# The second edge sort of a two-block graph network: ScalarE copies one operand of each compare into PSUM

### What is the reference?

```python
h = (x_flat @ W_gat).reshape(M, HEADS, NUM_EXPERTS)
a_src = (h * att_src).sum(-1);  a_dst = (h * att_dst).sum(-1)
e = leaky_relu(a_src[src] + a_dst[dst], negative_slope=0.2)
e_max = segment_max(e, dst);    ee = exp(e - e_max[dst])
alpha = ee / (segment_sum(ee, dst)[dst] + 1e-16)
agg = segment_sum(h[src] * alpha[:, :, None], dst)
scores = layernorm(agg + b_gat).mean(over heads)
topk_s, topk_i = top_k(scores, 2);  w = softmax(topk_s)
for ei in range(4):
    g = where(topk_i == ei, w, 0).sum(-1)
    out += g * (gelu(x @ W1[ei] + b1[ei]) @ W2[ei] + b2[ei])
```

### What was edited?

`attention` now allots the four banks of the tiles as one tensor `wide` of 128 x 2,048 numbers and cuts `seam`, `adm`, `low` and `wP` out of it, one bank each as before. The sort of attention 0 gets `wide` as `upper`. There, ScalarE copies the upper operand of each pair into `wide` (`lift`, 354 copies), and both compares of the pair read it there; the lower operand and the results stay in SBUF. A new semaphore `raised` counts the copies, and VectorE waits for it ahead of each pair. The first pair (d = 0) of a step uses two banks and the second (d = 1) the other two; a wide pair uses all four. The first sort of the program and attention 1 don't get `upper`.

```diff
+    def raised_as(self,view,d):
+        n=int(np.prod(view.shape[1:]))
+        flat=self.upper[:,d*1024:d*1024+n]
...
         def order(a,b,low,high,falls=False,into=None):
-            V.tensor_tensor(low_to,low(a),high(a),ALU.max if falls else ALU.min).then_inc(cmpd,1)
-            V.tensor_tensor(high_to,low(a),high(a),ALU.min if falls else ALU.max).then_inc(cmpd,1)
+            upper=high(a)
+            if self.upper is not None:
+                dve.wait_ge(self.raised,n[0]//2+1)
+                upper=self.raised_as(upper,int(falls))
+            V.tensor_tensor(low_to,low(a),upper,ALU.max if falls else ALU.min).then_inc(cmpd,1)
+            V.tensor_tensor(high_to,low(a),upper,ALU.min if falls else ALU.max).then_inc(cmpd,1)
...
     def scalar(self,act):
+        def lift(view,after,d=0):
+            if after: act.wait_ge(cmpd,after)
+            nc.scalar.copy(self.raised_as(view,d),view).then_inc(self.raised,1)
+            n[0]+=2
+        if self.upper is not None:
+            for k in range(1,BITS):
+                for j in range(k-1,-1,-1):
+                    before=n[0]
+                    for d in range(2):
+                        lift(part_of(keys[at][:,:],{membit(k):d,membit(j):1}),before if j==k-1 else before-2+2*d,d)
+            for j in range(BITS-1,-1,-1):
+                lift(part_of(keys[at][:,:],{membit(j):1}),n[0])
...
         for k in self.MERGES:
-            for h in range(2): lay(h,1-cur,flip)
-            for h in range(2): lay(h,1-cur)
+            for bits,flipped in ((range(k-BITS-1,-1,-1),flip),(range(10,6,-1),None)):
+                for h in range(2): lay(h,1-cur,flipped)
+                if self.upper is not None:
+                    for h in range(2):
+                        for s,m in enumerate(bits): lift(part_of(half(keys[(1-cur+s)%2],h),{m:1},BITS-1),n[0])
...
-            seam=r.pb("seam",[P,2,C])
+            wide=r.pb("wide",[P,4*T])
+            order=beside(Room(nc,ctx,tag+"s"),wide) if beside else None
+            seam=wide[:,0:2*C].rearrange("p (a c) -> p a c",a=2)
+            adm=wide[:,1*T:2*T].rearrange("p (c h) -> p c h",h=4)
```

More of the change, by code:

```diff
@@ L224, with __init__ @@
     PRE=sum(4*k for k in range(1,BITS))+2*BITS
-    def __init__(self, nc, r, edges, src_dram, dst_dram, keep):
+    def __init__(self, nc, r, edges, src_dram, dst_dram, keep, upper=None):
         self.nc,self.edges,self.src_dram,self.dst_dram,self.keep=nc,edges,src_dram,dst_dram,keep
+        self.upper,self.raised=upper,r.sem("raised")
         self.ei=r.sb("ei",[P,2,COLS],i32)
@@ L260, in ops_before @@
     def ops_before(self,k): return self.PRE+sum(sum(self.merge_ops(m)) for m in range(BITS+1,k))
+    def raised_as(self,view,d):
+        n=int(np.prod(view.shape[1:]))
+        names=[f"d{k}" for k in range(len(view.shape)-1)]
+        flat=self.upper[:,d*1024:d*1024+n]
+        if len(names)==1: return flat
+        return flat.rearrange("p ("+" ".join(names)+") -> p "+" ".join(names),**dict(zip(names,view.shape[1:])))
     def sync(self,sp):
@@ L427, in scalar @@
     def scalar(self,act):
-        nc,keys,turn=self.nc,self.keys,self.turn
+        nc,keys,turn,cmpd,half=self.nc,self.keys,self.turn,self.cmpd,self.half
         act.wait_ge(self.ready,1)
+        n=[0]
+        def lift(view,after,d=0):
[3 more added lines that the diff above has]
+        if self.upper is not None:
+            at=0
+            for k in range(1,BITS):
[3 more added lines that the diff above has]
+                        lift(part_of(keys[at][:,:],{membit(k):d,membit(j):1}),before if j==k-1 else before-2+2*d,d)
+                    at=1-at
+            for j in range(BITS-1,-1,-1):
+                lift(part_of(keys[at][:,:],{membit(j):1}),n[0])
+                at=1-at
         cur=(sum(range(1,BITS))+BITS)%2
@@ L453, in scalar @@
             else: flip=[(0,q,2*q,1.0),(q,q,2*q,-1.0)]
-            for h in range(2): lay(h,1-cur,flip)
-            cur=(cur+1+k-BITS)%2
-            for h in range(2): lay(h,1-cur)
-            cur=(cur+1+4+1+7)%2
+            for bits,flipped in ((range(k-BITS-1,-1,-1),flip),(range(10,6,-1),None)):
[3 more added lines that the diff above has]
+                        for s,m in enumerate(bits): lift(part_of(half(keys[(1-cur+s)%2],h),{m:1},BITS-1),n[0])
+                cur=(cur+1+len(bits))%2
+            if self.upper is not None:
+                if k<BITS+LOGP:
+                    lift(half(keys[cur],1),n[0])
+                    for h in range(2):
+                        for s,m in enumerate(range(6,-1,-1)): lift(part_of(half(keys[(cur+1+s)%2],h),{m:1},BITS-1),n[0])
+                else:
+                    lift(part_of(keys[cur][:,:],{BITS-1:1}).rearrange("p (a c) -> p a c",c=P),n[0])
+                    for s,m in enumerate(range(6,-1,-1)): lift(part_of(keys[(cur+1+s)%2][:,:],{m:1}),n[0])
+            cur=(cur+1+7)%2
+        if self.upper is not None: assert n[0]==self.ops_before(BITS+LOGP+1)
         act.wait_ge(self.lists,1)
@@ L1039, in attention @@
             r=Room(nc,ctx,tag+"1")
-            order=beside(Room(nc,ctx,tag+"s")) if beside else None
+            wide=r.pb("wide",[P,4*T])
+            order=beside(Room(nc,ctx,tag+"s"),wide) if beside else None
             g=Gather(nc,r,src,table,rows_d)
@@ L1049, in attention @@
             d=r.sb("d",[P,C,4])
-            seam=r.pb("seam",[P,2,C])
+            seam=wide[:,0:2*C].rearrange("p (a c) -> p a c",a=2)
             cont,brk=seam[:,0,:],seam[:,1,:]
-            adm=r.pb("adm",[P,C,4])
-            low=r.pb("low",[P,C,4])
-            wP=r.pb("wP",[P,C,4])
+            adm=wide[:,1*T:2*T].rearrange("p (c h) -> p c h",h=4)
+            low=wide[:,2*T:3*T].rearrange("p (c h) -> p c h",h=4)
+            wP=wide[:,3*T:4*T].rearrange("p (c h) -> p c h",h=4)
             out=r.sb("out",[P,2,C+1,HW])
@@ L2214, in build @@
         project(0,x1)
-        attend(0,x1,x2,lambda room: Ordering(nc,room,a["edges1"],src[1],dst[1],keep[1]))
+        attend(0,x1,x2,lambda room,wide: Ordering(nc,room,a["edges1"],src[1],dst[1],keep[1],wide))
         xs,dt,y=dram("xs",[P,B*PADT]),dram("dt",[NDT,NODES]),dram("y",[2,P,NODES])
```

### What does the profiler show before the change?

One profiled execution on the slowest core, in us unless ns is written; L12 is line 12 of the kernel. 1 busy time (PEld: TensorE's weight loads), 2 busy tenths in 40 slices (PEclk: granted clock), 3 DMA queues, 4 the chain that ended last, 5 costly groups with the idle time before them and its releaser, 6 DMA issues. The chain is left out here.

```text
span 17979.5 us, 237539 instructions
## 1 busy us (share of the span) xinstructions
PE 7273.0 (40%) x86506; PEld 3911.3 (22%) x86506; DVE 7920.9 (44%) x12617; ACT 4027.1 (22%) x6749; POOL 9760.8 (54%) x10003
## 2 busy tenths in 40 slices
PE   0179701422112221125799999873222112221114
PEld 0123301211111111012255555331111011111112
DVE  9978589511111111147588888641111111111128
ACT  0123201211000111003665656551111001111000
POOL 0012588777777777771110101147777777777764
PEclk9589855666556666567899999986666566665556
DMA  1011211422222222235211111343222222222226
GB/s 47 0 51 43 78 37 15 104 65 61 57 54 58 61 61 59 53 102 181 69 49 47 49 47 49 122 132 70 61 61 61 54 58 57 61 61 57 54 57 220
DMA packets 949418, 1207.43 MB, mean 67 GB/s; under 512 B 371956, under 2 KB 587092, under 8 KB 929236
## 3 DMA queue, kind: packets, MB, share of 16 engines
q1 hardware_dynamic: 394036, 571.90, 9.8%
q10 hardware_dynamic: 225888, 444.68, 7.3%
q0 software_dynamic: 328768, 179.97, 7.3%
HBM read 672.45 MB, written 523.25 MB: 67 GB/s over the span
## 5 line engine op out<-in xcount | busy, mean ns | idle before, releaser
L963 POOL DMA_INDIRECT g_got<-table,g_ring x8192 | 8040.0, 981 | 2518.7 <-issue 2489.1
L1160 DVE TENSOR_TENSOR g_z<-g_gs,g_adm 128x512 f32<-128x512 f32 x64 | 44.0, 688 | 6003.3 <-DMA g_gs<-rows 6003.3
L1004 PE MATMUL g_ffn<-g_xn,g_w 128*128 128x512 f32 x1024 | 559.8, 691 | 3962.7 <-ACT g_hid L1018 3936.6
L1004 PE MATMUL g0s_turn<-g_xn,g_w 128*128 128x512 f32 x1024 | 557.3, 688 | 3309.5 <-ACT g0s_ei L1018 3308.3
L1116 ACT ACTIVATE g_low<-g_z 128x512 f32<-128x512 f32 x64 | 38.5, 601 | 6722.5 <-DVE g_z L1160 6710.6
L529 POOL DMA_INDIRECT m2b_got<-dst,k_blki x256 | 243.6, 951 | 2174.7 <-DVE m2b_le L541 2114.1
L1004 PEld LDWEIGHTS g_ffn<-g_xn,g_w 128*128 128x128 f32 x1024 | 191.9, 216 | 4284.5 <-ACT g_hid L1018 4189.7
L1004 PEld LDWEIGHTS g0s_turn<-g_xn,g_w 128*128 128x128 f32 x1024 | 190.4, 215 | 3630.2 <-ACT g0s_ei L1018 3561.0
L1295 POOL DMA_INDIRECT g_tot<-state,k_last_row x512 | 579.0, 1131 | 156.1 <-issue 156.1
L529 POOL DMA_INDIRECT cb_got<-dst,k_blki x256 | 251.0, 981 | 725.0 <-DVE cb_le L541 661.9
L909 POOL DMA_INDIRECT ad<-h_hs,k_start_row x512 | 502.7, 982 | 240.6 <-issue 150.6
(11 more groups left out here) (437 smaller groups left out, 18327.7 us busy)
## 6 DMA issues: line engine op xcount, KB each, us to landing
g_got<-table,g_ring POOLq DMA_INDIRECT x8192
ffn<-g_y ACTq DMA_DIRECT2D x128, 1024.0 KB, 4.8
g_yin<-ffn SPq DMA_DIRECT2D x128, 1024.0 KB, 7.5
rows<-g_got SPq DMA_DIRECT2D x512, 192.0 KB, 1.9
g_gs<-rows ACTq DMA_DIRECT2D x64, 1536.0 KB, 6.3
state<-g_out ACTq DMA_DIRECT2D x64, 1536.0 KB, 5.4
h_x<-x SPq DMA_DIRECT2D x128, 256.0 KB
xn<-h_xn ACTq DMA_DIRECT2D x128, 256.0 KB
```

What stands on the lines that cost most here:

```text
L963: pool.indirect_dma_start(self.got[:,par,k,:],None,self.table,bass.IndirectOffsetOnAxis(ap=self.ring[:,par,k:k+1].bitcast(u32),axis=0)).th ...
L1004: TE.matmul(self.hP[:,f,:],self.w1[:,e,f*P:f*P+P],self.xs[:,par,:],start=True,stop=True).then_inc(self.up,1)
L1160: V.tensor_tensor(z[:,:,:],gs[:,par,:,16:20],adm[:,:,:],ALU.add).then_inc(shaped.sem,1)
```

### How fast was the old version?

| | us |
|---|---|
| median of 3 runs | 17989.77 (17969.37 to 17993.69) |
| the profiled execution | 17981.01 |
| its span, first to last instruction | 17979.5 |
| POOL busy in the span | 9760.8 (54%) |
| VectorE busy | 7920.9 (44%) |
| gathers of both attentions, L963, 8,192 of them | 8040.0 busy |
| idle time of POOL just before them | 2518.7 |

### Faster or slower?

The kernel now needs 1.7% less time.

| | before | after |
|---|---|---|
| median | 17985.99 us | 17679.44 us (17660.63 to 17696.22, 4 runs) |
| ratio | | 0.9828, 95% interval 0.9815 to 0.984 |
| profiled execution | 17981.01 us | 17696.22 us |

The account below looks back on a forecast made before the run. The prediction took POOL's gathers to bound attention 0's first part. The freed hold gives 297 us, with compares, copies and banks adding nothing on the path: 17989.8 - 297 = 17693 us, range 17660 to 17750.

Parts of the forecast that it names:

- The bound: Attention 0's first part ends when POOL has issued 4,096 gathers, one per 1.248 us at the free pace.
- The hold: Gathers beside the sort's compares take 1.570 us instead of 0.943; moving the second operand from SBUF gives back 297 us.
- The copies: ScalarE's 328 small and 26 wide copies take 1.04 and 1.92 us; the sort gets 342 us longer, off the path.
- the same 233 places: VectorE's waits for copies in the sort: 11 first steps of stages, 196 small and 26 wide copies.
- The catching up: Tiles of attention 0 start 342 us later, catch up, and wait for gathers again from tile 12, near 4,320 us.
- No change: Rival: the hold comes from the compare's SBUF write or gapless compares, so the end stays at 17990 us; chance 0.05.
- copies that hold: Rival: ScalarE's copies hold gathers too and compares go on holding, 126 us more, 18116 us; chance 0.02.
- Half of it: Rival: mixed operands free one compare per pair or halve the delay, 17842 us; chance 0.06 for half or another part.
- Tiles that bound: Rival: the sort gets so long that tiles bound; gain shrinks once the first tile's step passes 5676 us; chance 0.01.

Follow-up runs that it names:

- eight copies: The changed kernel with each ScalarE copy done eight times instead of once; measured 18273.1 us, ratio 1.0176.
- unused copies: The changed kernel with all 354 copies and waits kept, but both compares reading the upper operand in SBUF; measured 18073.77 us, ratio 1.0056.
- exchanged inputs: The changed kernel with each compare's two inputs exchanged, PSUM copy first and SBUF operand second; measured 17694.02 us, ratio 0.9831.
- doubled copies: The changed kernel with each copy done twice, the second behind the first; measured 17673.02 us, ratio 0.9839.
- spaced run: The kernel before, no PSUM copies; in the second sort each compare waits for the one ahead, wide compares in two halves; 17715.32 us, ratio 0.9856.

### Why was the prediction right?

**The bound.** That the first part ends with POOL's 4,096 gathers held in each kernel but the one with eight copies, where the tiles took over at the place worked out for it.

**The hold.** The 297 us that gathers lost beside compares came back as 298.6 between the first and the last gather. The 0.82 us that the prediction read from two gathers holds for all: in the trace of before, the 286 gathers of more than 1.2 us that begin between 2360 and 3240 us end 0.81 to 0.83 us behind the end of a compare. The step from "compares hold gathers" to "the second SBUF operand does" rested on a few rows of other instructions; the unused copies and the exchanged inputs show it for the compares themselves. The Trainium skill, page "SBUF — State Buffer", section "Who interferes with whom", says that a VectorE instruction with two SBUF inputs contends with a GpSimd instruction that reads SBUF, which these runs agree with (in the mean 1.570 us per gather beside two SBUF inputs, 0.950 beside one). The sentence there that infers that `tensor_tensor` leaves descriptor generation alone, because that needs the write half of the ports, doesn't fit this case: the new compares write to SBUF like the old ones and their gathers are free, and the old ones held them. The prediction named only this sentence, which speaks against the hold, and not the one ahead, which speaks for it. The gathers here read their indices (`g_ring`) from SBUF; no run shows whether a DMA of POOL without indices would be held.

**The copies.** 1.04 and 1.92 us were set, 1.041 and 1.882 measured. 342 us of new waiting were set, 356 - 12 = 344 measured, in the same 233 places. That they lie off the path was shown from both sides, by the doubled copies (nothing) and by eight of them (slower).

**The catching up.** Tile 12 near 4,320 us was set; tile 12 waited, from 4,368 to 4,448.

**The rivals.** "No change" and "copies that hold" fell with the gathers at 0.94 us. "Half of it" was put at 17842 us with too simple a thought: a kernel with half the compares freed gains nothing, since a hold doesn't divide. "Tiles that bound" needs what I said it needs: the eight copies reached it.

**The size.** The gathers' row gives 298.6 us, the two medians 306.6 and the two profiled executions 284.8; what differs from the row is spread between executions. The four runs of the changed kernel lie between 17660.6 and 17696.2, so that the lowest is only just above the lower bound of 17660.

What the prediction did not see is how cheaply the same could be had. It read the 0.82 us behind each compare and stopped there. With the 0.30 us that POOL spends between two gathers and about 0.12 from a gather's start to the moment at which it is held (0.944 - 0.82, an estimate from these rows), the next gather is ready 1.24 us behind the end of a compare, and in stages 1 to 11, with a compare every 1.14 us, the following compare has ended 0.1 us before that and the one behind it is under way. That is why nearly every gather there had to wait for a second compare. The rows behind those in the earlier trace rows show one: the gather that ended at 2365.87 had got through behind the compare that ended at 2365.05, and the next one begins at 2366.17, just inside the second compare after that.

```profile
2364.97 1.22 DVE L297 TENSOR_TENSOR g0s_keys<-g0s_keys 128x1024 f32<-128x1024 f32 x1
2366.11 1.22 DVE L296 TENSOR_TENSOR g0s_keys<-g0s_keys 128x1024 f32<-128x1024 f32 x1
2366.17 1.97 POOL L963 DMA_INDIRECT g_got<-table,g_ring  x1 [0.30 <-issue]
```

### What carries over to other kernels?

If POOL issues indirect DMAs on the path, look at how long one takes beside two-input VectorE instructions; where both inputs lay in SBUF, moving one to PSUM freed it here (1.570 to 0.950 us), and an idle ScalarE can pay for the copies as long as the work behind it has slack. Work out that slack as a moment, from the pace of the bound and the pace of what catches up, before costing copies one by one. And when one engine blocks another for whole instructions, compare the two periods: a gain or a loss comes in steps, and 0.15 us more from compare to compare (1.29 instead of 1.14) did nearly what 354 copies did.

### What did the runs show of the hardware that I had not expected?

- A held gather gets through at the boundary between two compares even when the next compare begins before the one ahead has ended (in stages 1 to 11 of the kernel before, compares of 1.22 us begin 1.14 apart, and one gather per 2.18 us got through), so back-to-back compares don't lock POOL out for good. In the spaced run one got through per compare, 1.29 us each.
- With every second compare freed there was no gain in stages 1 to 11 (135 gathers in 290 us, against 133).
- A compare that waits for the one ahead on VectorE itself starts 1.25 us after it in the merges of the kernel before and 1.29 in the spaced run, where without the wait it is 1.14: 0.11 to 0.15 us for the wait.
